# A sandwich block of attention and feed-forward: tail normalisations on ScalarE, the gate as a hyperbolic tangent, a second v buffer in the first batch, and slots written out

**Trace summary.** The page is one execution under the profiler, slowest core; times in us unless marked ns, Lnnn a source line. Parts: engine busy times, 40 slices in busy tenths (PEclk is TensorE's granted clock), DMA queues, the critical chain, the costliest instruction groups (busy, mean ns, idle before and its releaser), DMA issues.

```text
span 2869.2 us, 56969 instructions
## 1 busy us (share of the span) xinstructions
PE 2701.1 (94%) x18056; PEld 1688.3 (59%) x18056; DVE 2131.5 (74%) x3442; ACT 1734.3 (60%) x3055; POOL 936.8 (33%) x1481
## 2 busy tenths in 40 slices
PE   7878788999999999999999999999999999999976
PEld 5434344666666666666666666666666666555556
DVE  5545545787888788888878887888888887777767
ACT  3545555666666666666656666666666666666632
POOL 2212122333333333333333333333333333333334
PEclk9888889999999999999999999999999999999987
DMA  8343344555545554555455455545654555344430
GB/s 215 82 124 82 97 108 127 143 155 163 150 134 152 161 148 133 157 161 150 132 159 154 125 154 163 146 132 156 163 151 129 156 161 154 95 128 127 119 125 19
DMA packets 409536, 393.95 MB, mean 137 GB/s; under 512 B 38944, under 2 KB 365984, under 8 KB 409248
## 3 DMA queue, kind: packets, MB, share of 16 engines
q1 hardware_dynamic: 335248, 350.11, 45.0%
q10 hardware_dynamic: 74000, 40.33, 4.7%
HBM read 140.39 MB, written 108.00 MB: 87 GB/s over the span
## 4 chain that ended last, share of the span: by engine, by line
PE 85%; DVE 5%; DMA 4%; issue 3%; POOL 1%; ACT 1%; SPq 0%; DVEq 0%; POOLq 0%; ACTq 0%
PE context L1430 32%; PE score L1420 25%; PE side L1397 17%; PE side L1366 6%; PE context L1366 5%; DMA v_scr<-v_out 2%; DVE neg_max L1055 1%; DMA v_pair<-v_scr 1%; PE side L1372 1%; DMA v_scr<-e_ring 1%; DVE c_out L1014 1%; DVE v_out L1050 0%; PE context L1445 0%; ACT c_out L864 0%; ACT e_ring L826 0%
## 5 line engine op out<-in xcount | busy, mean ns | idle before, releaser
L826 ACT ACTIVATE e_ring<-score,neg_max 128x1024 f32<-128x1024 f32 x1024 | 1138.0, 1113 | 856.2 <-DVE neg_max L1055 845.8
L1055 DVE TENSOR_REDUCE neg_max<-score 128x1 f32<-128x1024 f32 x1024 | 1219.7, 1213 | 411.6 <-PE score L1420 411.0
L1430 PE MATMUL context<-e_ring,v_scaled 128*64 128x512 f32 x4096 | 957.0, 609 | 38.3 <-POOL v_scaled L648 38.2
L1420 PE MATMUL score<-q,k_own 64*128 64x512 f32 x3072 | 842.6, 406 | 54.5 <-DVE xn L1014 30.0
L1420 PE MATMUL score<-q,k_moved 64*128 64x512 f32 x3072 | 841.0, 406 | 1.6
L1420 PEld LDWEIGHTS score<-q,k_own 64*128 64x128 f32 x3072 | 546.8, 187 | 314.6 <-ACT e_ring L826 207.4
L1430 PEld LDWEIGHTS context<-e_ring,v_scaled 128*64 128x64 f32 x4096 | 276.0, 139 | 587.2 <-issue 525.9
L1420 PEld LDWEIGHTS score<-q,k_moved 64*128 64x128 f32 x3072 | 546.9, 187 | 73.6 <-ACT e_ring L826 10.4
L648 POOL TENSOR_TENSOR v_scaled<-v_pair,e_inv 128x128 f32<-128x128 f32 x512 | 202.4, 401 | 1063.8 <-DVE e_inv L1059 953.6
L1397 PE MATMUL side<-xt,w 64*128 64x512 f32 x3024 | 502.5, 387 | 0.0
L1397 PEld LDWEIGHTS side<-xt,w 64*128 64x128 f32 x3024 | 391.3, 184 | 58.6
(11 more groups left out here) (212 smaller groups left out, 3090.5 us busy)
## 6 DMA issues: line engine op xcount, KB each, us to landing
k_moved<-k_own SPq DMA_DIRECT2D x256, 256.0 KB, 3.7
w<-w SPq DMA_DIRECT2D x126, 320.0 KB, 5.9
c_scr<-c_out ACTq DMA_DIRECT2D x63, 512.0 KB, 5.9
v_pair<-v_scr SPq DMA_DIRECT2D x63, 512.0 KB, 5.3
c_low_scr<-c_out SPq DMA_DIRECT2D x63, 512.0 KB, 5.5
v_scr<-v_out SPq DMA_DIRECT2D x112, 256.0 KB, 2.3
c_in<-c_scr SPq DMA_DIRECT2D x56, 512.0 KB, 4.0
c_in<-c_low_scr SPq DMA_DIRECT2D x56, 512.0 KB, 5.0
```

The costliest lines, as they stand in the source:

```text
L826: act.activation(e_ring[:, (2 * kt + h) % (2 * E_KEYS), :], score[h][:, :], ACT.Exp, bias=neg_max[:, kt % 2, h:h + 1], accum_out=e_sum[:, ...
L1055: dve.reduce_max(neg_max[:, kt % 2, h:h + 1], score[h][:, :], AX.X, negate=True).then_inc(max_done, 1)
L1420: mm = pe.matmul(score[h][:, halves(c)], k[rows, kp, keys], q_tile(qp, par, c)[rows, :], start=term == 0, stop=term == 2)
L1430: mm = pe.matmul(context[head_rows(h), halves(c)], v_scaled[:, kt % E_KEYS, head_rows(h)], e_ring[:, (2 * kt + h) % (2 * E_KEYS), halves(c ...
```

**Timings so far.**

| what | value |
|---|---|
| time, median of 3 (lowest to highest) | 2875.95 us (2872.96 to 2877.73) |
| the profiled execution: time | 2871.19 us |
| the profiled execution: span | 2869.2 us |
| TensorE clock granted, mean | 0.969 |
| TensorE (PE) busy | 2701.1 us (94%) |
| VectorE (DVE) busy | 2131.5 us (74%) |
| ScalarE (ACT) busy | 1734.3 us (60%) |
| GpSimd (POOL) busy | 936.8 us (33%) |
| 60 to 459 us (first batch): PE busy, clock | 311.79 of 399 us, 0.86 |
| 459 to 860 us: PE busy, clock | 399.63 of 401 us, 1.00 |
| 860 to 2452 us: PE busy, clock | 1585.46 of 1592 us, 1.00 |
| 2452 to 2735 us: PE busy, clock | 268.07 of 283 us, 1.00 |
| 2735 to 2870 us (tail): PE, DVE, ACT, POOL busy | 95.00, 93.88, 35.31, 54.34 of 135 us |

**Task.**

```python
def layernorm(x, eps=1e-05):
    return (x - mean(x)) / sqrt(var(x) + eps)            # over the last axis

# x: (8, 1024, 256) float32; 16 heads of 64
def attention(x):
    q, k, v = (einsum('bsd,hpd->bhsp', x, W) + bias for each of q, k, v)
    scores = einsum('bhqp,bhkp->bhqk', q, k) / sqrt(64)
    attn = softmax(scores, axis=2)                        # over the queries
    return concat(einsum('bhqk,bhkp->bqhp', attn, v)) @ l_w.T + l_b

def ffn(x):
    x_prev = x shifted by one token, zeros first
    xr, xk = mu_r * x + (1 - mu_r) * x_prev, mu_k * x + (1 - mu_k) * x_prev
    r = sigmoid(xr @ W_r.T)
    return r * (square(relu(xk @ W_k.T)) @ W_v.T)

x = x + layernorm(attention(layernorm(x)))
x = x + layernorm(ffn(layernorm(x)))
```

**Modification.**

- The tail's normalisations of the attention output and of the feed-forward output move from VectorE to ScalarE, as one activation with scale rstd and a bias that GpSimd computes in two further small steps.
- The gate sigmoid(z) was 1 / (1 + exp(-z)): an exponential and an addition on ScalarE and a reciprocal on VectorE. It becomes 0.5 + 0.5 tanh(z / 2), both steps on ScalarE, in all slots and in the tail.
- In the first batch the second half of v goes to the tile mix, so that neither half waits for the other's store. In every slot but the last of a batch, the load of the next v_pair is issued at the slot's start, with one semaphore for each of its two buffers. In the first batch the low context is stored ahead of v, the split of the weights on ScalarE and GpSimd comes after the next slot's first exponentials and scalings, and TensorE no longer waits at the slot's end for the split of xn (the next slot's first side product still does).
- The loops over batches 2 to 5 and over the first six slots of the last batch are written out.

```diff
@@ -70,6 +70,7 @@
         v_pair = sb("v_pair", [P, 2, KT, P])
         v_scaled = sb("v_scaled", [P, E_KEYS, P])
         v_out = sb("v_out", [P, HALF])
+        mix = sb("mix", [P, 2, DC, P])
         v_bias = sb("v_bias", [P, HP])
         c_out = sb("c_out", [P, 2, S], F32R)
         c_in = sb("c_in", [P, 2, PAIRS, P], F32R)
...
@@ -97,6 +97,7 @@
         stats = sb("stats", [P, 4, 6])
         mean_var = sb("mean_var", [P, 4, 2])
         var_eps, rstd = sb("var_eps", [P, 4]), sb("rstd", [P, 4])
+        neg_mean, shift = sb("neg_mean", [P, 4]), sb("shift", [P, 4])
         eps = sb("eps", [P, 1])
         first_stats = v_scaled[:, 0, 0:6 * KT].rearrange("p (t s) -> p t s", s=6)
         first_mean = v_scaled[:, 1, 0:2 * KT].rearrange("p (t s) -> p t s", s=2)
...
@@ -156,8 +158,8 @@
         XN = "high low v1 v0".split()
         POST = "bias stats mean norm x1 x1_stats x1_mean y".split()
         MIX = "diff mix high".split()
-        TAIL = "square high gate product stats mean norm out".split()
-        FF = "relu exp sum".split()
+        TAIL = "square high product stats mean norm out".split()
+        FF = "relu tanh gate".split()
         AHEAD = {
             "pe": ((context_done, E_KEYS), (xn_transposed, 1), (v_done, 2), (qk_done, 4), (att_done, 1),
                    (y_transposed, 1), (ffr_done, 1), (ffv_done, 1)),
...
@@ -249,14 +251,12 @@
             batch(0, 0, depth=0)
             for p in range(PAIRS):
                 slot(Slot(8 + p, 1, p, p % 2, 1, depth=min(p + 1, 4)))
-            with fori(1, B // 2 - 1) as pair_of_batches:
-                for odd in range(2):
-                    batch(pair_of_batches * 2 + odd, odd)
+            for b in range(2, B - 2):
+                batch(b, b % 2)
             batch(B - 2, 0, xt_last=False)
             first = SLOTS - 8
-            with fori(0, 3) as q:
-                for par in range(2):
-                    slot(Slot(q * 2 + (first + par), B - 1, q * 2 + par, par, 1, pre=False, xt=False))
+            for p in range(6):
+                slot(Slot(first + p, B - 1, p, p % 2, 1, pre=False, xt=False))
             slot(Slot(first + 6, B - 1, 6, 0, 1, pre=False, xt=False, w=False))
             slot(Slot(first + 7, B - 1, 7, 1, 1, pre=False, xt=False, w=False, qk=False, more=False))
 
@@ -274,6 +274,11 @@
         raw_x = raw[:, 4 * S:6 * S].rearrange("p (t d) -> p t d", d=D)
         raw_wv = raw[:, 0:2 * S].rearrange("p (k c) -> p k c", k=DC)
         first_wv = (c_out[:, :, :], c_in[:, :, :, :].rearrange("p k g c -> p k (g c)"))
+
+        def v_out_tile(s, c):
+            if s.thin and c == V_ORDER[1]:
+                return mix[:, :, :, :].rearrange("p w c t -> p (w c t)")
+            return v_out[:, :]
 
         def k_tile(part, par, c):
             return k_own[c][:, part, :]
@@ -320,6 +325,7 @@
         FIRST_AT_QK = (context[:, halves(0)], context[:, halves(1)], side[1][:, :], side[0][:, :])
         FIRST_AT_XN = score[0][:, 0:D]
 
+        zero = not_first[:, 1:2]
         T_FF, T_MIX, T_ATT, T_OUT = (SLOTS - d for d in (11, 10, 9, 8))
 
         def t_at(n, first, steps, step):
@@ -412,11 +418,11 @@
                 sp.dma_start(w_raw[:, :, Dh:W_COLS], wqk[pair]).then_inc(w_raw_dma, 16)
                 sp.dma_start(w_raw[:, :, 0:Dh], wqk[pair][:, :, Dh:P]).then_inc(w_raw_dma, 16)
 
-            def store_v(j, b, t, c):
+            def store_v(j, b, t, c, tile):
                 sp.wait_ge(xn_step, xn_at(j, ("v0", "v1")[c]))
                 sp.sem_inc(sp_passed, 1)
                 sp.dma_start(v_scr[b, 4 * c:4 * c + 4, :, t, :].rearrange("g p c -> p g c"),
-                             v_out[:, :].rearrange("p (g c) -> p g c", c=P)).then_inc(v_out_dma, 16)
+                             tile.rearrange("p (g c) -> p g c", c=P)).then_inc(v_out_dma, 16)
 
             def swap_rows(dst, src, done):
                 for r in range(2):
@@ -438,7 +444,7 @@
             def load_v(i, par):
                 sp.wait_ge(v_scaled_done, i * 8)
                 sp.sem_inc(sp_passed, 1)
-                sp.dma_start(v_pair[:, par, :, :], v_scr_slots[i]).then_inc(v_pair_dma, 16)
+                sp.dma_start(v_pair[:, par, :, :], v_scr_slots[i]).then_inc(v_pair_dma[par], 16)
 
             def move_k(n, par, c):
                 sp.wait_ge(lo_done, lo_at(n, QK.index(("k", c))))
@@ -516,10 +522,13 @@
                 move_xn(0, 0, 1, 0)
 
             def slot(s):
+                early_v = s.more and s.p < PAIRS - 1
                 if s.xt:
                     load_x(s.i + 1)
                 if s.out:
                     load_context(s.i - 8, s.b * 256 + 32, s.i - 7)
+                if early_v and not s.first:
+                    load_v(s.i + 1, 1 - s.par)
                 if s.w:
                     load_w(s.i + 2, (s.p + 2) % PAIRS)
                 if s.qk:
@@ -532,23 +541,28 @@
                     for d in first_v_dma:
                         sp.wait_ge(d, 16 * KT // 4)
                         sp.sem_inc(sp_passed, 1)
+                    load_v(s.i + 1, 1 - s.par)
+                if s.thin:
+                    move_k(s.i + 1, 1 - s.par, 1)
+                    store_low_context(s.i, s.b, s.p)
                 if s.post:
                     sp.wait_ge(tail_step, tail_at(s.i - 11, "out"))
                     sp.sem_inc(sp_passed, 1)
                     load_residual(s.i - 9, x1[:, 1 - s.par, :])
                 if s.pre:
                     for c in V_ORDER:
-                        store_v(s.i, s.b + 1, s.p, c)
-                if s.qk:
+                        store_v(s.i, s.b + 1, s.p, c, v_out_tile(s, c))
+                if s.qk and not s.thin:
                     move_k(s.i + 1, 1 - s.par, 1)
-                if s.more:
+                if not s.more:
+                    load_tail()
+                elif not s.thin:
+                    store_low_context(s.i, s.b, s.p)
+                if s.more and not early_v:
                     if s.pre:
                         sp.wait_ge(v_out_dma, s.i * 32 + 48)
                         sp.sem_inc(sp_passed, 1)
                     load_v(s.i + 1, 1 - s.par)
-                    store_low_context(s.i, s.b, s.p)
-                else:
-                    load_tail()
                 if s.w:
                     move_w(s.i + 2)
                 if s.xt:
...
@@ -643,7 +657,7 @@
                 pool.wait_ge(inv_done, i * 8 + (kt + 1))
                 pool.sem_inc(pool_passed, 1)
                 if kt == 0:
-                    pool.wait_ge(v_pair_dma, i * 16 + 16)
+                    pool.wait_ge(v_pair_dma[par], i // 2 * 16 + 16)
                     pool.sem_inc(pool_passed, 1)
                 pool.tensor_tensor(v_scaled[:, kt % E_KEYS, :].rearrange("p (h c) -> p h c", h=2),
                                    v_pair[:, par, kt, :].rearrange("p (h c) -> p h c", h=2),
...
@@ -730,25 +744,35 @@
                 if s.more:
                     scale_v(s.i + 1, other, 0)
                     scale_v(s.i + 1, other, 1)
-
-            def tail_power(row, moments_done, at, done, n):
+                if s.thin:
+                    split_w(s.i + 2)
+
+            def tail_power(row, moments_done, at, done, n, shifted):
+                steps = 4 if shifted else 2
                 pool.wait_ge(moments_done, at)
                 pool.tensor_tensor(var_eps[:, row:row + 1], mean_var[:, row, 1:2], eps[:, :], ALU.add).then_inc(done, 1)
-                pool.wait_ge(done, n * 2 + 1)
+                if shifted:
+                    pool.tensor_tensor(neg_mean[:, row:row + 1], zero, mean_var[:, row, 0:1],
+                                       ALU.subtract).then_inc(done, 1)
+                pool.wait_ge(done, n * steps + steps // 2)
                 pool.tensor_tensor(rstd[:, row:row + 1], var_eps[:, row:row + 1], neg_half[:, :],
                                    ALU.pow).then_inc(done, 1)
+                if shifted:
+                    pool.wait_ge(done, n * steps + 3)
+                    pool.tensor_tensor(shift[:, row:row + 1], neg_mean[:, row:row + 1], rstd[:, row:row + 1],
+                                       ALU.mult).then_inc(done, 1)
 
             def tail_att_power(n):
                 pool.wait_ge(t_att_norm, n - T_ATT)
-                tail_power(LN_ATT, t_att, t_at(n, T_ATT, 3, 3), t_att_power, n - T_ATT)
+                tail_power(LN_ATT, t_att, t_at(n, T_ATT, 3, 3), t_att_power, n - T_ATT, True)
 
             def tail_x1_power(n):
                 pool.wait_ge(t_y, n - T_ATT)
-                tail_power(LN_X1, t_x1, t_at(n, T_ATT, 3, 3), t_x1_power, n - T_ATT)
+                tail_power(LN_X1, t_x1, t_at(n, T_ATT, 3, 3), t_x1_power, n - T_ATT, False)
 
             def tail_ff_power(n):
                 pool.wait_ge(t_ff_norm, n - T_FF)
-                tail_power(LN_FF, t_ff, t_at(n, T_FF, 3, 3), t_ff_power, n - T_FF)
+                tail_power(LN_FF, t_ff, t_at(n, T_FF, 3, 3), t_ff_power, n - T_FF, True)
 
             def tail_ka_low(n):
```

(138 more changed lines are left out.)

**Estimate beforehand.** TensorE was taken to set the time nearly everywhere, except in the first batch and the tail. The first batch's 52 us and 12 us for the loop's turn and tail gave 64 us: 2876 to 2812 us, range 2785 to 2845.

**After the run.** Change in run time: -2.3%.

| | before | after |
|---|---|---|
| time, median (lowest to highest) | 2874.45 us (2871.53 to 2877.73) | 2807.85 us (2804.99 to 2809.33) |
| ratio to before, 95% interval | 1 | 0.9767 (0.975 to 0.9784) |
| the profiled execution: time, span | 2871.19, 2869.2 us | 2809.33, 2807.5 us |
| TensorE clock granted, mean | 0.969 | 0.981 |
| ScalarE's copies of the context: first, ninth, last of 64 | 89.1, 492.6, 2753.2 us | 88.0, 430.4, 2690.2 us |

The kernel became 66.6 us faster in the medians. The two profiled executions lie 61.7 us apart, since that of before was at the low end of its runs and that of after at the high end; sums made from traces are compared with 61.7 us.

The account below looks back on a forecast made before the run.

Parts of the forecast that it names:

- wait for v_scaled: At the first batch's slot ends, TensorE's waits on GpSimd's v_scaled: seven expected to go by loading v_pair earlier, 32 us.
- The first batch: Its slot ends: 66 us from shorter waits and less low clock, less 14 us for the later weight move, thus 52 us.
- the loop's turn: Where a loop iteration ends: written-out slots remove a 5 us stall, part of 12 us together with the tail.
- wait for the xn split: First batch's slot ends: most of 29.5 us goes since the scores no longer stand behind VectorE's split, 22 us.
- busy time by the clock: Context matmuls after the first batch's waits: about 1.5 us of low clock goes at each slot end, 12 us.
- wait for the moved weights: First batch: the weight split comes later, the next slot sooner, so its move is late some 2 us a slot, 14 us back.
- The tail's gain: Tail: the 1.75 us reciprocal leaves the entry; normalisations on ScalarE save about 0.5 us in each of nine rounds, less longer GpSimd steps.

**Why the prediction was right in its size and wrong in its parts.**

**The outcome and its cause.** The forecast was 2812 us (2785 to 2845), the measured time 2807.85 us. The cause is the end of each slot in the first batch. There v left through one tile, store, second add, store, and only then was the next v_pair loaded, so the next slot's context products stood still. With everything put back that was changed in the first batch, and the rest left changed, the kernel took 2869.32 us, so the first batch carries 61.5 us of the 66.6 us. Within it, putting back the late load alone costs 43.6 us and putting back the single tile alone 26.9 us. Each of the two brings back the wait for v_scaled (v_pair scaled by the inverse sums on GpSimd) by a way of its own: the load behind the stores (66.8 us of waiting at eight slot ends), or the inverse sums, which on VectorE stand behind the second add and with it behind the first store (37.9 us, against 8.1 us in the changed kernel).

**That the total came so near is in part luck.** The first batch gave 9 us more than forecast, and the rest less: of 12 us forecast for the loop's turn and the tail, the kernel with the first batch put back kept 6.1 us. The 12 us themselves were rounded up: a stall of 5 us, 1.75 us and nine rounds of 0.5 us make 11.25 us, before anything is taken off for the longer GpSimd steps.

**The first batch, forecast 52 us, measured 61.2 us in the traces.** The account of the traces, TensorE's waits and busy time in the first batch, before against after:

| term | forecast | measured |
|---|---|---|
| wait for v_scaled, 36.2 to 8.1 us | 32 | 28.1 |
| wait for the xn split, 29.5 us to none | 22 | 29.5 |
| wait for the v add ahead of the transposes, 16.9 to 7.8 us | not in the sum | 9.1 |
| busy time by the clock, 316.6 to 302.6 us | 12 | 14.0 |
| wait for the moved weights, none to 12.6 us at six slot ends and 3.8 us at the seventh | -14 | -16.4 |
| wait for exponentials, 4.2 to 6.5 us | not in the sum | -2.3 |
| sum | 52 | 62.0 |

The step that failed is the size of the first batch's term: the 9.1 us in front of the transposes were left out, and too little was given to the xn split (xn is the next slot's normalised and transposed input, which VectorE splits into its two parts). The transposes waited 2.1 us a slot, since the low part of the context and the last maximum stood ahead of the first add of v on VectorE; now that add stands ahead of the low part, and the wait is 1.0 us. Neither this order nor the earlier store of the low context was undone alone: the wait kept its 7.8 us in the kernels with only the late load or only the single tile, and was back at 16.9 us with the whole first batch put back. Of the eight waits for v_scaled seven went, as forecast (31.7 us), and the eighth, whose load must stay late, grew from 4.5 to 8.1 us, since TensorE now comes to it without having waited for xn.

**The reason given for the xn term was wrong.** It was said that this wait goes because the scores no longer stand behind the split. With that wait put back alone the kernel took 2800.14 us, no longer than without it. The split used to be late because VectorE's second add waited for the first store (2.5 us at one slot end); with a second tile and the first add moved ahead, and the wait put back, TensorE waits for it 2.1 us a slot (16.6 us in all) and not 3.7. These 2.1 us are hidden: in that run the wait for the moved weights fell from 12.6 to 0.8 us. It is one slack, spent either here or there. Nor is this term one of its own: with the wait left out and only the late load put back, the wait for v_scaled was 66.8 us, as much as both waits together had been (36.2 and 29.5 us).

**The weights' move was foreseen, about as large as it is, with half of its reason.** The forecast put it down to the later split and the earlier next slot. With the split back at its old place alone the wait was still 11.4 us and the kernel took 2804.05 us. The move then went out only 1.1 us earlier, since SyncE issues it behind both stores of v, and took 5.0 to 6.4 us to land instead of 4.3 to 4.5 us; meanwhile a slot of the first batch is now about 9 us shorter at most ends (50.8 to 41.9 us at the first). Issuing the move ahead of the stores was not tried.

**The low clock was right.** Behind the wait of before the sixteen context matmuls took 5.09 to 6.64 us, wholly or in part at the low clock, and 3.58 us at the full one. By the granted clock the first batch went from 0.86 to 0.95. The Trainium skill (TensorE: Matmul & The Clock Gate, Part 1: The HAM clock gate) tells of the two levels, 1.2 and 2.4 GHz, with the low one after idling; the traces agree: 0.86 in the first batch with its idle slot ends, 1.00 in the middle stretch without them.

**The loop's turn was right, and shows only in part.** Where a loop iteration ended in the kernel before, one slot took 47.8 us, with an issue gap of 4.98 us on TensorE; written out it takes 42.2 us, 5.6 us less. The loop over the last batch turned twice, and its slots took 41.0 us there as elsewhere. The Trainium skill (Runtime: NRT & Kernel Launch, Instruction fetch mechanics) says that a taken branch can force a fetch of the target's page before work goes on; the gap agrees with that, and no run here shows the fetch itself. Nothing stalled on the written-out code elsewhere: the middle stretch is 99% busy at full clock. Yet between the ninth and the last of ScalarE's 64 copies of the context, one for each slot, the traces are only 0.8 us apart (2260.6 and 2259.8 us). The traces of the five other kernels with the changed code in this stretch have 2255.3 to 2258.4 us, 2.2 to 5.3 us less than before, so the single trace of the changed kernel understates it. Of the 4.8 us that are missing there 2.1 us lie in the last slot's end, which takes 38.8 to 42.1 us in kernels with the same code there, and 4.0 us at the five other batch ends (209.7 against 205.7 us), less 1.3 us at all other slots. Every changed kernel is 2.2 to 4.7 us longer at these five ends than the kernel before. There the v_pair load, late as before, is now issued behind the low context's store (L465); at one of them the rows read

```profile
1375.53 0.37 SPq L465
1376.09 6.21 DMA v_pair<-v_scr
```

That this order costs the 4.0 us is read from the trace alone; it was not undone.

**The tail's gain, some 6 us, did not come.** Forecast were 1.75 us at the entry and 0.5 us in each round. With the gate and the tail put back alone the kernel took 2802.79 us, not more than the changed one. The tail took 116.0 us before, 117.3 us after and 116.6 us with them put back. Its round is a loop through all engines in order. A round of before and one of after, from the chain:

```profile
2821.15 0.44 DVE stats L1020
...
2822.29 1.63 DVE mix L1313 x4
2823.95 0.64 ACT mix_hi L960
```

```profile
2728.47 0.44 DVE stats L1060
...
2729.37 0.25 POOL var_eps L753
...
2729.84 0.55 POOL rstd L758
2730.47 0.34 POOL shift L762
2730.86 0.49 issue
2731.34 0.62 ACT k_moved L996
```

Before, ScalarE's split of mix (mix_hi) waited for the mixing on VectorE. Now the split (k_moved, the same work for a tile in the other buffer) stands behind the moved normalisation on ScalarE (in the 0.49 us ahead of it), which waits for four small steps on GpSimd. From the start of the statistics to this split there were 2.80 us (2821.15 to 2823.95) and are 2.87 us (2728.47 to 2731.34): the loop has changed its way and kept its length. The normalisation is also slower there, 600 ns on ScalarE against 400 ns (attention) and 310 ns (feed-forward) on VectorE in a round. The way from the last context copy to the first tile's normalised residual (the second layer norm) fell from 14.8 to 13.6 us, with the reciprocal of 1.75 us gone from the chain. The seven rounds after it went from 69.2 to 70.5 us and the rest to the end from 32.0 to 33.2 us. With the same code the tail took 114.8 to 118.2 us in other traces, so these differences of about 1 us show no loss, only that no gain came. The 28 us of work taken from VectorE had stood in the shadow of the round.

**The gate.** The hyperbolic tangent took 384 ns on 128x256, as the exponential did, and the second step 410 ns in both, so nothing was lost on ScalarE.

**What to carry to other kernels.**

Where a buffer goes out and another comes in at a stage's end, ask of each transfer which data it really needs: a load that needs none of this stage's results can start a stage earlier, and here that was most of the gain. When a wait is taken away, look for what comes next within its length; a wait that is shown as gone may only have moved, and the next one in the queue (here the move of the weights) takes part of it back. Work taken from an engine is worth something only if it ends last in the loop: 119 us less of VectorE's time bought nothing that shows here.

**What the runs showed of the hardware that was not expected.**

A normalisation of 128x256 as one activation with scale and bias from tiles took 600 ns on ScalarE, where a copy with constant scale and bias of a tile of that shape took 410 ns. The same two normalisations had taken 400 and 310 ns in VectorE's form; a third one of that form in the same round took 800 ns in most rounds, before and after.

A store of v (256 KB) that is issued right behind the store of the low context (512 KB) took 3.6 to 4.9 us to land. In the kernel before, where the low context is stored last, 13 of the 14 stores of v between 85 and 440 us took 2.3 to 2.6 us, and the fourteenth 3.9 us.
